# Expert loop written out for 64 experts, rows gathered eight ahead, six weight sets, weight loads without a wait for additions

**Profiler page.** One profiled execution on the slowest core, in us unless ns is written; L12 is line 12 of the kernel. 1 busy time (PEld: TensorE's weight loads), 2 busy tenths in 40 slices (PEclk: granted clock), 3 DMA queues, 4 the chain that ended last, 5 costly groups with the idle time before them and its releaser, 6 DMA issues. The chain is left out here.

```text
span 2008.4 us, 23935 instructions
## 1 busy us (share of the span) xinstructions
PE 1742.8 (87%) x7201; PEld 1211.6 (60%) x7201; DVE 1101.6 (55%) x2379; ACT 693.6 (35%) x1316; POOL 575.7 (29%) x862
## 2 busy tenths in 40 slices
PE   6997999999888998988599999968888878888786
PEld 5884545554466666766477677745555555556564
DVE  5436667766357676765874787763333333333332
ACT  3120555555424534444324222213232223323232
POOL 2003233345503343333541311102222222222222
PEclk9996999999999988989799999989889899989888
DMA  6235456655215000000201100158878788787874
GB/s 246 95 145 154 135 147 169 173 149 150 68 44 195 1 1 1 1 0 21 82 1 62 44 19 35 57 201 268 259 242 284 248 272 269 258 268 242 275 256 130
DMA packets 120637, 284.50 MB, mean 142 GB/s; under 512 B 23456, under 2 KB 35232, under 8 KB 120288
## 3 DMA queue, kind: packets, MB, share of 16 engines
q1 hardware_dynamic: 106208, 247.71, 35.9%
q0 software_dynamic: 14336, 35.66, 8.7%
HBM read 224.03 MB, written 54.69 MB: 139 GB/s over the span
## 5 line engine op out<-in xcount | busy, mean ns | idle before, releaser
L1850 POOL DMA_INDIRECT out_x<-e_y,row_out x64 | 100.8, 1575 | 485.2 <-ACT e_y L1908 481.2
L839 ACT ACTIVATE probs<-bank 128x512 f32<-128x512 f32 (+3 forms) x384 | 167.6, 503 | 194.3 <-PE bank L787 192.8
L1886 PE MATMUL bank<-w_gate,xgt 128*128 128x352 f32 x512 | 208.0, 561 | 0.0
L1954 DVE TENSOR_TENSOR e_hidden<-e_silu,bank 128x352 f32<-128x352 f32 x64 | 33.4, 521 | 269.6 <-issue 219.0
L1105 PE MATMUL bank<-ln_xt_hi,gu_codes 128*128 128x512 f32 x352 | 149.7, 425 | 36.2 <-ACT gate_sum L1120 15.8
L762 PE MATMUL bank<-k_stack,q_stack 96*128 96x512 f32 (+3 forms) x384 | 147.3, 404 | 28.9 <-DMA k_stack<-qk_parts 15.7
L1886 PE MATMUL bank<-w_up,xgt 128*128 128x352 f32 x512 | 163.9, 463 | 0.0
L1866 PE MATMUL bank<-ident,xg 128*128 128x128 f32 x256 | 50.0, 324 | 116.7 <-DMA xg<-expert_rows,row_in 115.9
L1886 PEld LDWEIGHTS bank<-w_gate,xgt 128*128 128x128 f32 x512 | 115.0, 236 | 58.9 <-issue 31.8
L882 DVE CUSTOM_DVE_ANT_0 masked_scores<-bank,wide_mask 128x128 bf16<-128x128 f32 (+3 forms) x256 | 116.2, 483 | 58.1 <-PE bank L762 57.1
L787 PE MATMUL bank<-q_stack,k_stack 98*128 98x512 f32 (+3 forms) x384 | 141.6, 384 | 2.2 <-ACT probs L839 1.8
(11 more groups left out here) (242 smaller groups left out, 3899.1 us busy)
## 6 DMA issues: line engine op xcount, KB each, us to landing
w_gate<-in_w_gate SPq DMA_DIRECT2D x64, 704.0 KB, 5.6
w_up<-in_w_up SPq DMA_DIRECT2D x64, 704.0 KB, 7.6
w_down<-in_w_down SPq DMA_DIRECT2D x64, 512.0 KB, 8.0
q_stack<-qk_parts SPq DMA_DIRECT2D x96, 128.0 KB, 3.9
k_stack<-qk_parts SPq DMA_DIRECT2D x96, 128.0 KB, 4.0
w_down<-in_w_down SPq DMA_DIRECT2D x64, 192.0 KB, 8.5
qk_parts<-qk_stage_hi SPq DMA_DIRECT2D x32, 256.0 KB, 2.0
qk_parts<-qk_stage_lo SPq DMA_DIRECT2D x32, 256.0 KB, 2.3
```

Of the source, the lines that this page charges most:

```text
L839: act.activation(probs[u % PROBS][:, 0:cols], m.bank[EXPB[u % 3]][:, 0:cols], ACT.Exp, scale=scale).then_inc(exp_ready, 1)
L1850: pool.indirect_dma_start(out=a["out"][:, :], out_offset=bass.IndirectOffsetOnAxis(ap=row_out[u][:, :], axis=0), in_=y[u % 2][:, :], in_of ...
L1886: last = pe.matmul(m.bank[bank[u % 2]][:, 0:F], xt[u % 2][:, k, :], w[u][:, k, :], start=(k == 0), stop=(k == KT - 1))
```

**Timings so far.**

- time, median of three (lowest, highest): 2006.24 us (2005.0, 2006.75)
- the profiled execution: its time / its span: 2010.12 us / 2008.4 us
- granted TensorE clock, mean: 0.936
- PE busy: 1742.8 us (87%)
- PE weight loads busy: 1211.6 us (60%)
- DVE busy: 1101.6 us (55%)
- ACT busy: 693.6 us (35%)
- POOL busy: 575.7 us (29%)
- DMA moved: 284.50 MB, mean 142 GB/s
- launching an addition (L1850): x64, mean 1575 ns on POOL
- SyncE waiting behind additions, 1332 to 1990 us: 474.4 us, 60 times

**Reference program.**

```python
x = x + _L0_attn_ref(...); x = x + _L0_ffn_ref(...); x = x + _L1_attn_ref(...)
# _L1_ffn_ref: H = 512, F = 352, E = 64, TOP_K = 6, CAP = 128
scores = softmax(x @ gate_w.T); topk_w, topk_idx = top_k(scores, 6)
buf = rows of x sorted by expert, at most 128 per expert   # [64, 128, 512]
g = silu(einsum('ech,ehf->ecf', buf, w_gate))
u = einsum('ech,ehf->ecf', buf, w_up)
d = einsum('ecf,efh->ech', g * u, w_down)
y = for each token, the sum of its rows of d, each times its topk_w
y = y + silu(x @ sh_gate.T) * (x @ sh_up.T) @ sh_down.T
```

**Modification.** The hardware loop is gone: all engines have the 64 experts as straight code, with constant addresses and wait values. Gathered rows and their indices get eight buffers (`AHEAD`), the weights six sets (`R`), `y` and the output indices four (`YS`). The weight loads no longer wait for `add_begun`; gate and up wait for `up_done`, and down alone waits for `down_ready`. Addition e still waits until addition e - 1 has landed.

```diff
-    R = 4
+    R, AHEAD, YS = 6, 8, 4
-    AHEAD = R
-    xg = [arena.put(f"xg{i}", [P, XS], F32) for i in range(R)]
+    xg = [arena.put(f"xg{i}", [P, XS], F32) for i in range(AHEAD)]
-    y = [arena.put(f"e_y{i}", [P, D], F32) for i in range(2)]
+    y = [arena.put(f"e_y{i}", [P, D], F32) for i in range(YS)]
...
-    def over_experts(engine, step):
-
-        for e in range(R):
-            step(e, e, 0)
-        with engine.Fori(1, GROUPS - 1) as g:
-            for u in range(R):
-                step(g * R + u, u, g)
-        for e in range(E - R, E):
-            step(e, e % R, GROUPS - 1)
+    def loads_of(e):
+
+        return e // R if e % R < PREFETCHED else e // R + 1
...
+            for i in range(3):
+                sp.wait_ge(gathered[i], 16)
+            for e in range(PREFETCHED, E):
+                u = e % R
                 need(sp, up_done, e - R + 1)
+                load_gate_up(sp, a, weights[u], e, gu_loaded[u])
                 need(sp, down_ready, e - R + 1)
-                need(sp, add_begun, e - R + 1)
-                load_gate_up(sp, a, weights[u], e, gu_loaded[u])
                 load_down(sp, a, weights[u], e, down_loaded[u])
-            over_experts(sp, step)
...
-            def gather(e, u):
-
-                need(pool, y_ready, e - R + 1)
-                wait_apart(pool, row_in_ready, e + 1, row_in_ready)
+            def gather(e):
+                u = e % AHEAD
+                need(pool, y_ready, e - AHEAD + 1)
+                pool.wait_ge(row_in_ready, e + 1)
...
+            for e in range(AHEAD):
+                gather(e)
+            for e in range(E):
                 pool.wait_ge(row_out_ready, e + 1)
                 pool.wait_ge(y_ready, e + 1)
-                wait_apart(pool, added, 16 * e, row_out_ready)
-                pool.indirect_dma_start(out=a["out"][:, :], out_offset=bass.IndirectOffsetOnAxis(ap=row_out[u][:, :], axis=0),
-                                        in_=y[u % 2][:, :], in_offset=None, compute_op=ALU.add,
-                                        engine_sem=add_begun).then_inc(added, 16)
-                if exists(e + AHEAD):
-                    gather(e + AHEAD, (u + AHEAD) % R)
+                need(pool, added, 16 * e)
+                pool.indirect_dma_start(out=a["out"][:, :], out_offset=bass.IndirectOffsetOnAxis(ap=row_out[e % YS][:, :], axis=0),
+                                        in_=y[e % YS][:, :], in_offset=None, compute_op=ALU.add).then_inc(added, 16)
+                if e + AHEAD < E:
+                    gather(e + AHEAD)
...
-                need(act, added, 16 * (e - 1))
-                act.activation(y[u % 2][:, :], m.bank[YB[u % 2]][:, :], ACT.Copy,
-                               scale=xg[u][:, bass.ds(D + e, 1)]).then_inc(y_ready, 1)
+                need(act, added, 16 * (e - YS + 1))
+                act.activation(y[e % YS][:, :], m.bank[YB[e % 2]][:, :], ACT.Copy,
+                               scale=xg[e % AHEAD][:, D + e:D + e + 1]).then_inc(y_ready, 1)
...
-                wait_apart(dve, added, 16 * (e - R + 1), row_in_ready)
-                dve.tensor_copy(row_out[u][:, :], m.slot_rows[:, bass.ds(e, 1)]).then_inc(row_out_ready, 1)
+                need(dve, added, 16 * (e - YS + 1))
+                dve.tensor_copy(row_out[e % YS][:, :], m.slot_rows[:, e:e + 1]).then_inc(row_out_ready, 1)
```

More of the change, by code:

```diff
@@ L407, in need @@
         engine.wait_ge(semaphore, value)
[L410 to L416, removed]
 GU_COLS, DOWN_COLS = KT * 2 * I0, G0 * D
@@ L1397, in load_gate_up @@
     for w, name in zip(weights, ("w_gate", "w_up")):
-        src = a[name][bass.ds(e, 1)].rearrange("o (p k) n -> p (o k) n", p=P)
+        src = a[name][e:e + 1].rearrange("o (p k) n -> p (o k) n", p=P)
         sp.dma_start(w[:, :, :], src).then_inc(loaded, 16)
 def load_down(sp, a, weights, e, loaded):
-    w, src = weights[2], a["w_down"][bass.ds(e, 1)]
+    w, src = weights[2], a["w_down"][e:e + 1]
     sp.dma_start(w[:, 0:DOWN_FULL, :], src[:, 0:DOWN_FULL * P, :].rearrange("o (k p) n -> p (o k) n", p=P)).then_inc(loaded, 16)
@@ L1764, in experts_phase @@
 def experts_phase(nc, m, a):
+    R, AHEAD, YS = 6, 8, 4
     arena = Arena(nc, m.after_slots + PREFETCHED * 4 * (2 * KT * F + (DOWN_FULL + 1) * D))
-    R = 4
-    GROUPS = E // R
     GF = (F + P - 1) // P
@@ L1776, in experts_phase @@
     w_gate, w_up, w_down = zip(*weights)
-    row_in = [arena.put(f"row_in{i}", [P, 1], U32) for i in range(R)]
-    row_out = [arena.put(f"row_out{i}", [P, 1], U32) for i in range(R)]
-    AHEAD = R
-    xg = [arena.put(f"xg{i}", [P, XS], F32) for i in range(R)]
+    row_in = [arena.put(f"row_in{i}", [P, 1], U32) for i in range(AHEAD)]
+    row_out = [arena.put(f"row_out{i}", [P, 1], U32) for i in range(YS)]
+    xg = [arena.put(f"xg{i}", [P, XS], F32) for i in range(AHEAD)]
     xt = [arena.put(f"xgt{i}", [P, KT, P], F32) for i in range(2)]
@@ L1790, in experts_phase @@
     TILES = ((slice(0, P), slice(0, GF - 1)), (slice(0, rows[GF - 1]), slice(GF - 1, GF)))
-    y = [arena.put(f"e_y{i}", [P, D], F32) for i in range(2)]
+    y = [arena.put(f"e_y{i}", [P, D], F32) for i in range(YS)]
+    assert arena.at <= SBUF_END
     XB, GATEB, UPB, HB, YB = 0, (1, 2), (3, 4), 5, (6, 7)
@@ L1797, in experts_phase @@
     down_loaded = [s(f"e_down_loaded{i}") for i in range(R)]
-    gathered = [s(f"gathered{i}") for i in range(R)]
+    gathered = [s(f"gathered{i}") for i in range(AHEAD)]
     row_in_ready, row_out_ready, x_turned, xt_ready = s("row_in_ready"), s("row_out_ready"), s("e_x_turned"), s("e_xt_ready")
@@ L1802, in experts_phase @@
     h_turned, ht_ready, down_done, y_ready = s("e_h_turned"), s("e_ht_ready"), s("e_down_done"), s("e_y_ready")
-    added, add_begun = s("expert_added"), s("expert_add_begun")
-    def exists(e):
-        return not isinstance(e, int) or 0 <= e < E
-    def over_experts(engine, step):
-        for e in range(R):
-            step(e, e, 0)
-        with engine.Fori(1, GROUPS - 1) as g:
-            for u in range(R):
-                step(g * R + u, u, g)
-        for e in range(E - R, E):
-            step(e, e % R, GROUPS - 1)
+    added = s("expert_added")
+    def loads_of(e):
+        return e // R if e % R < PREFETCHED else e // R + 1
     with nc.Block() as block:
@@ L1842, in gather @@
                 pool.indirect_dma_start(out=xg[u][:, :], out_offset=None, in_=a["xs"][:, :],
                                         in_offset=bass.IndirectOffsetOnAxis(ap=row_in[u][:, :], axis=0)).then_inc(gathered[u], 16)
-            def step(e, u, g):
+            for e in range(AHEAD):
+                gather(e)
+            for e in range(E):
                 pool.wait_ge(row_out_ready, e + 1)
                 pool.wait_ge(y_ready, e + 1)
-                wait_apart(pool, added, 16 * e, row_out_ready)
-                pool.indirect_dma_start(out=a["out"][:, :], out_offset=bass.IndirectOffsetOnAxis(ap=row_out[u][:, :], axis=0),
-                                        in_=y[u % 2][:, :], in_offset=None, compute_op=ALU.add,
-                                        engine_sem=add_begun).then_inc(added, 16)
-                if exists(e + AHEAD):
-                    gather(e + AHEAD, (u + AHEAD) % R)
@@ L1855, in _ @@
-            for e in range(AHEAD):
-                gather(e, e)
-            over_experts(pool, step)
+                need(pool, added, 16 * e)
[3 more added lines that the diff above has]
+                    gather(e + AHEAD)
             pool.wait_ge(added, 16 * E)
@@ L1861, in _, with turn_x @@
         def _(pe):
-            def turn_x(e, u, g):
-                pe.wait_ge(gathered[u], 16 * (g + 1))
+            def turn_x(e):
+                u = e % AHEAD
+                pe.wait_ge(gathered[u], 16 * (e // AHEAD + 1))
                 need(pe, xt_ready, e)
@@ L1867, in turn_x, with down @@
                 last.then_inc(x_turned, 1)
-            def down(e, u, g):
+            def down(e):
                 pe.wait_ge(ht_ready, e + 1)
@@ L1872, in down @@
                 need(pe, y_ready, e - 1)
-                b = u % 2
+                b = e % 2
                 product3(pe, m.bank[YB[b]][:, :],
@@ L1876, in down @@
                           for k, r in enumerate(rows)]).then_inc(down_done, 1)
-            def step(e, u, g):
-                if exists(e + 1):
-                    turn_x(e + 1, (u + 1) % R, g if u < R - 1 else g + 1)
+            turn_x(0)
+            for e in range(E):
+                if e + 1 < E:
+                    turn_x(e + 1)
                 pe.wait_ge(xt_ready, e + 1)
-                need(pe, gu_loaded[u], 32 * (g if u < PREFETCHED else g + 1))
+                need(pe, gu_loaded[e % R], 32 * loads_of(e))
                 need(pe, hidden_ready, e - 1)
@@ L1885, in step @@
                     for k in range(KT):
-                        last = pe.matmul(m.bank[bank[u % 2]][:, 0:F], xt[u % 2][:, k, :], w[u][:, k, :],
```

(61 more changed lines are left out.)

**Estimate beforehand.** Three near limits, TensorE 7.6 us, transfers 7.8 us and additions 6.7 to 8.6 us, gave 8.6 us per expert instead of 10.3 to 10.4: 1.75 us x 62 experts is 109 us less, so 1897 us, range 1855 to 1948.

**After the run.** Change in run time: -3.9%.

The changed kernel takes 1927.46 us (1923.25 to 1932.73), against 2006.24 us before: a ratio of 0.961, with a 95% interval of 0.9572 to 0.9649. That is 79 us less. Forecast were 1897 us, with a range of 1855 to 1948 us.

What follows compares the result with a forecast made beforehand.

Steps and rivals of the forecast that it cites:

- the wait for gathers goes: Expert stage: with gathers eight ahead, the wait ending the loop of two experts (10.1 us per expert) has three loops' slack.
- the weights lose their wait for additions and get more slack: Weight loads on SyncE: they no longer wait for additions and get two more sets of slack; no separate size given.
- The term for the additions: Series of additions in the expert stage: 1.6 us launch plus 5.1 to 7.0 us landing, 6.7 to 8.6 us per expert.
- the start and the tail: Before and after the middle of the expert stage: both stay as they are, with no gain counted.
- TensorE's 7.6 us: Expert stage: TensorE needs about 7.6 us per expert where it isn't stopped, a limit that stays.
- the transfers' 7.8 us: Expert stage: 2.73 MB per expert at 349 GB/s takes 7.8 us, a limit that stays.
- Most of the slow matmuls go: TensorE in the expert stage: most half clock matmuls, eight behind some 3 us idle per loop, go with the gather wait.
- Straight code as a danger: Code for 64 experts fetched through full DMA engines: at 11 us per expert about 2045 us; slower given 0.05.

**Why the time was inside the range and the reasons only half right.**

**The main cause.** Gathers eight ahead and the written out loop gained 123 us, and taking the weights' wait for additions away gave about 44 us of it back. In steps, from 2006 us: the loop written out alone took 1966.3 us; with gathers eight ahead added, 1883.5 us; the whole change, which also frees the weights and has two more weight sets and two more buffers for `y`, 1927.5 us. Putting only the wait back into the whole change gave 1877.3 us. Removing it from the 1883.5 us kernel, sets and buffers untouched, gave 1935.9 us (with the change's load order, gate and up waiting for less than down). So the wait is worth about 50 us, and the extra sets and buffers gain some 6 to 8 us, which is hardly more than the runs scatter.

**How the wait helped.** It let the weights of an expert start only once an addition had been launched: in the 1883.5 us kernel 0.09 us behind the launch's end. The addition then landed 5.7 us after its launch began, in the median (4.6 to 9.0 us). Without the wait the weights start when their set comes free, by TensorE's and VectorE's progress, often in the middle of the landing: in the changed kernel it took 8.2 us in the median, and 7.7 us in the 1883.5 us kernel without its wait. As each addition waits for the one before, landing plus about 0.8 us is the shortest time between two. That landing depends on the weight bytes beside it is shown: with 1.08 MB of 2.73 MB per expert left out, it fell to 6.6 us. That it is the order of starts, the addition's own transfers in front of the weights, is argued and not shown alone: with the wait put back into the whole change, the weights again started 0.07 us behind the launch, and landing fell only to 7.1 us. That this series was the changed kernel's limit is shown too: split in two independent series, with the same bytes, it took 1867.7 us. The Trainium skill, page "DMA: Bandwidth & Descriptors", section "Queues, rings and completion order", says that a DMA engine takes turns between its queues by packets. Additions go through the software queue and weights through the hardware queue, and the landings of 8.2 us beside weights against 4.7 to 5.2 us without them agree with that; no run here shows the turns themselves.

**The step "the wait for gathers goes".** Right, and it was worth 83 us with the rest as before (1966.3 to 1883.5 us). In the changed kernel TensorE waits for a gather once, at the start.

**The step "the weights lose their wait for additions and get more slack", taken as a help.** This is the step that failed. SyncE had stood 474 us in that wait, which looked like time to be had. With gathers four ahead and the weights freed, the written out kernel did gain, 1966.3 to 1937.8 us. But both measures don't add up: with the weights free, gathers at four ahead took 1922.1 us and at eight 1927.5 us, no difference that the runs' spread allows to see. At four the gather loop is still the limit (33% of the chain of waits from 1400 to 1850 us, additions 3%) with launches 8.8 us apart; at eight it is the series of additions (83%), at 9.4 us, because its landings are long. With gathers eight ahead, taking the wait away cost about 50 us, so the 474 us were no time to be had.

**The term for the additions.** The prediction took 1.6 us of launch and 5.1 to 7.0 us of landing, 6.7 to 8.6 us. The landing time of the profile begins at the launch's start, so the launch was counted twice and the 0.8 us to the next launch not at all. The right form is landing plus 0.8 us, which is 8.2 + 0.8 = 9.0 us for the median and 8.6 + 0.8 = 9.4 us for the mean landing; measured were 9.41 us between launches over 1400 to 1850 us, where 8.6 us had been forecast. From 1400 to 1500 us, while the weights filled the new sets at 334 GB/s, landings even took about 10 us.

**Why the time still fell inside the range.** That was in part luck. The middle's pace alone, 10.35 - 9.41 = 0.94 us less for 62 experts, is 58 us, or 1948 us: the very end of the range. The prediction had left the start and the tail as they were. In fact SyncE starts the last weights at 1868 us, and the last eleven launches of the changed kernel stand 6.6 us apart, where before the last sixteen stood 10.1 us apart. Over all 64 additions the step fell from 10.22 us to 8.95 us, which is 1.27 x 63 = 80 us and the measured gain. The middle's pace fell 0.81 x 62 = 50 us short of the forecast, and the faster tail, which the prediction had not, gave back some 20 of them.

**TensorE's 7.6 us and the transfers' 7.8 us.** Both were sound, though the two times quoted for the first, 1602.76 and 1610.5 us, lie 7.8 us apart; from one hidden turn to the next it is 7.6 us (1602.43 to 1610.04 us). With three quarters of gate and up left out, TensorE had no idle time and took 7.62 us per expert. With two series of additions the transfers ran at 345 to 348 GB/s beside a TensorE 98 to 100% busy. "Most of the slow matmuls go" was right as well: before, 20 of 46 groups of eight gate matmuls between 1400 and 1880 us lasted over 2.9 us instead of 2.53 us, behind waits of 3 to 5.5 us for a gather; in the changed kernel 8 of 52; with the wait put back, none.

**Straight code as a danger.** It was the strongest way to a slower kernel, and it was the other way round: written out alone, the kernel gained 40 us. The two instruction queues took 0.2% and 0.1% of the transfer engines' time in the changed kernel, 0.2% and 0.1% before. With the code written out alone, launches came 9.65 us apart instead of 10.35 us. The traces show TensorE waiting 2.3 us for the mean gather it waited for instead of 3.6 us, and fewer matmuls at half clock, but which part of the loop (computed wait values, computed addresses, the branches) cost this was not tried and stays open.

**What to carry to other kernels.**

A wait of a bulk transfer for a small serial one can be a priority: before taking it away, ask whether the small one will then land beside the bulk, and whether a chain runs through its landing. Where two loops need nearly the same time, take them apart and test each part alone; a part that gains by itself can cost once the other is in. Read a landing time with its starting point, and add the time from landing to the next launch instead of the launch. Two kernels that take the same time need not have the same limit: look at the chain of waits in each.

**What was not expected of the hardware.**

An indirect addition of 256 KB lands 4.7 to 5.2 us after its launch begins with no weights in flight (the last five of the changed kernel), and in 8.2 us (7.4 to 11.1 us) beside weights that keep the transfer engines over 90% busy.

GpSimd's launch of an addition lasts 1.57 us, but 2.42 us where it begins 0.25 us behind the start of a VectorE subtraction of two SBUF operands of 128x1024. In the changed kernel the landing starts both. The two instructions, in its timeline:

```profile
1610.14 1.82 DVE L1929 TENSOR_TENSOR e_down_lo<-w_down,e_down_hi 128x1024 fp32r<-128x1024 f32 x2
...
1610.38 2.42 POOL L1825 DMA_INDIRECT out_x<-e_y,row_out  x1 [4.51 <-DVE row_out L1906]
```

Meeting such a subtraction isn't enough; where in it the launch begins counts. Over seven of the kernels, the launch lasted 2.40 to 2.44 us when it began about 0.2 us behind the start of the pair of subtractions, 1.74 to 1.81 us at 0.9 us behind, and 1.57 to 1.61 us at 1.1 us. At 1.2 to 1.3 us, early in the second of the pair, it was up to 2.09 us again, and at 1.7 us 1.57 to 1.62 us. Launches that began before the pair stayed at 1.54 to 1.58 us. So the launch is held for about what is left of the subtraction that is running (the second of the pair, of 96x512 and 0.68 us, starts 1.14 us behind the first). With eight buffers for the output indices, so that VectorE's copy no longer waits for the landing, all launches of 1400 to 1850 us were back at 1.57 to 1.59 us. The Trainium skill, page "SBUF — State Buffer", section "Who interferes with whom", says that a VectorE instruction with two SBUF inputs contends with GpSimd's reads, and infers that it does not stall descriptor generation. The launch reads its row numbers from SBUF, so its growth by 0.85 us agrees with the first. Against the inference it decides only for the launch as a whole; which part of the launch was held no run shows. It cost the kernel little: with the short launches it took 1916.2 us instead of 1927.5 us, with intervals that overlap, at an unchanged landing (8.4 us).
